# Set-up of a language-tower kernel in another order, and the split of the MLP weights in eleven parts

## What was changed

The 5 scale weights and the 5 combination weights are loaded first, on two queues; several small loads go out on ScalarE's queue. VectorE starts the levels, takes the softmax in between and finishes the levels after the reduction. ScalarE forms the arguments (three multiplications for each block of positions), ordered so that the 448 columns that are reduced modulo 2 pi lie together; the other 320 are left as they are. The blocks follow each other through reduction, sine, absolute value and cosine. GpSimd makes six diagonal matrices of the coefficients, and TensorE sums over the scales with them, twelve f32 products of 128 columns a block. The split of wqkv and wo on ScalarE comes last in the set-up. The f16 parts of w1 and w2 are made in eleven parts: 256 columns in step 4, 384 in each of the steps 5 to 14. The diff, cut to its core:

```diff
+        FIRST_PART, HIDDEN_PARTS, PART = 4, 10, 384
+
+        def hidden_part(t):
+
+            rest = W1 + HC * D - HIDDEN_PARTS * PART
+            return slice(0, rest) if isinstance(t, int) else ds(t * PART + (rest - (FIRST_PART + 1) * PART), PART)
...
-        w1_hl = carve("hw", [2, DC, HC * P], F16)
-        w2_hl = carve("hw", [2, HC, D], F16)
+        W1 = DC * HC * P
+        w_hl = carve("hw", [2, W1 + HC * D], F16)
+        w1_hl = [w_hl[:, hl, 0:W1].rearrange("p (c n) -> p c n", c=DC) for hl in range(2)]
+        w2_hl = [w_hl[:, hl, W1:].rearrange("p (c n) -> p c n", c=HC) for hl in range(2)]
...
+            load(small[:, SW:SW + 5], scale_w.unsqueeze(0).to_broadcast([P, 5]), "small_in")
+            load(fr, freqs.rearrange("s h -> (s h)").unsqueeze(0).to_broadcast([P, NS * HALF]), "freqs_in")
             load(tok16[:, :], x, "tok16_in")
-            load(cols[:, :], columns, "small_in")
-            load(fr, freqs.rearrange("s h -> (s h)").unsqueeze(0).to_broadcast([P, NS * HALF]), "small_in")
-            load(fadj, freq_adj.unsqueeze(0).to_broadcast([P, HALF]), "small_in")
-            load(small[:, SW:SW + 5], scale_w.unsqueeze(0).to_broadcast([P, 5]), "small_in")
-            load(small[:, CW:CW + 5], comb_w.unsqueeze(0).to_broadcast([P, 5]), "small_in")
-            load(small[:, CLIP:CLIP + 1], clip_x.unsqueeze(0).to_broadcast([P, 1]), "small_in")
-            load(small[:, CLIP + 1:CLIP + 2], clip_down.unsqueeze(0).to_broadcast([P, 1]), "small_in")
...
             load(w_qkv_raw, wqkvT.rearrange("(c p) n -> p c n", p=P), "wqkv_in")
-            sp.wait_ge(sem("lev_ready"), 1)
-            sp.dma_start(lev_dram, lev_i[:, :]).then_inc(sem("lev_out"), 16)
-            sp.wait_ge(sem("proj_zero"), 1)
+            sp.wait_ge(sem("zeros"), 5)
...
             load(b1_c[:, :], b1, "bias_in")
+            load(tokb[:, 0, 0, :], x[0:1, :].to_broadcast([P, S]), "tok_in0")
+            load(tokb[0:LV, 0, 1, :], x[0:1, :].to_broadcast([LV, S]), "tok_in0")
+            sp.wait_ge(sem("parts"), PARTS["levels"])
+            load(lev_dram, lev_i[:, :], "lev_out")
             sp.wait_ge(sem("lev_out"), 16)
+            load(tokb[LV:P, 0, 1, :], lev_dram[0:1, :].to_broadcast([P - LV, S]), "tok_in0")
...
-            pe.wait_ge(sem("tab_in"), 80)
+            pe.wait_ge(sem("prec_in"), 32)
             pe.matmul(bank1[0][:, 0:D], op_sb[0:7, :], prec_raw[0:7, :], start=True, stop=True
                       ).then_inc(sem("prec_mm"), 1)
+            pe.wait_ge(sem("diag_c"), NS)
+            for k in range(NT):
+                pe.wait_ge(sem("sines"), 2 * k + 2)
+                for n in range(NS):
+                    for half in range(2):
+                        at = n if half == 0 else (NS + 1 + n if n < NS - 1 else NS)
+                        mm = pe.matmul(bank2[k][:, half * HALF:(half + 1) * HALF], diag_c[:, n, :], sc[:, k, at, :],
+                                       start=(n == 0 and half == 0), stop=(n == NS - 1 and half == 1))
+                mm.then_inc(sem("pos_sum"), 1)
...
-            act.wait_ge(sem("softmax_in"), 1)
-            A(small[:, SW:SW + 12], small[:, SW:SW + 12], ACT.Exp).then_inc(sem("softmax_exp"), 1)
+            act.dma_start(small[:, CW:CW + 5], comb_w.unsqueeze(0).to_broadcast([P, 5])).then_inc(sem("small_in"), 16)
+            act.dma_start(cols[:, :], columns).then_inc(sem("freqs_in"), 16)
+            act.dma_start(fadj, freq_adj.unsqueeze(0).to_broadcast([P, HALF])).then_inc(sem("freqs_in"), 16)
+            for at, src in ((CLIP, clip_x), (CLIP + 1, clip_down)):
+                act.dma_start(small[:, at:at + 1], src.unsqueeze(0).to_broadcast([P, 1])).then_inc(sem("clip_in"), 16)
+            act.wait_ge(sem("parts"), PARTS["softmax"])
+            A(small[:, SW:SW + 10], small[:, SW:SW + 10], ACT.Exp).then_inc(sem("softmax_exp"), 1)
+            act.wait_ge(sem("freqs_in"), 48)
+            act.wait_ge(sem("parts"), PARTS["freqs"])
+            for k in range(NT):
+                av = arg[:, k, :].rearrange("p (a e) -> p a e", e=QUARTER)
+                for dst, src in ((av[:, 0:NS], fr[:, :, 0:QUARTER]), (av[:, NS:NS + 1], fr[:, NS - 1:NS, QUARTER:HALF]),
+                                 (av[:, NS + 1:2 * NS], fr[:, 0:NS - 1, QUARTER:HALF])):
+                    A(dst, src, ACT.Identity, scale=cols[:, k:k + 1]).then_inc(sem("arg"), 1)
+            A(small[:, 63:64], cols[:, 5:6], ACT.Sin)
+            scv = sc.rearrange("p t s (h e) -> p t (s h) e", e=2)
+            for k in range(NT):
+                act.wait_ge(sem("arg"), 3 * k + 3)
+                act.wait_ge(sem("sin_arg"), SIN_STEPS // NT * (k + 1))
+                A(scv[:, k, :, 0], arg[:, k, :], ACT.Sin).then_inc(sem("sines"), 1)
+                A(turns[:, k, :], arg[:, k, :], ACT.Abs).then_inc(sem("cos_arg"), 1)
+                act.wait_ge(sem("cos_arg"), k + 1)
+                A(scv[:, k, :, 1], turns[:, k, :], ACT.Sin, scale=-1.0, bias=cols[:, 4:5]).then_inc(sem("sines"), 1)
+                if k == 0:
+                    act.wait_ge(sem("prec_mm"), 1)
+                    act.wait_ge(sem("parts"), PARTS["scales"])
+                    A(prec_s, bank1[0][:, 0:D], ACT.Identity, scale=small[:, KPRE:KPRE + 1]).then_inc(sem("tab_hi"), 1)
+                    act.wait_ge(sem("tab_in"), 48)
+                    A(tab_hl[:, 0, 1], raw_tab[:, 1, :], ACT.Identity, scale=small[:, KB:KB + 1]).then_inc(sem("tab_hi"), 1)
+            act.wait_ge(sem("clip_in"), 32)
+            A(small[:, CLIP:CLIP + 2], small[:, CLIP:CLIP + 2], ACT.Exp, scale=-1.0).then_inc(sem("softmax_exp"), 1)
+            act.wait_ge(sem("parts"), PARTS["table"])
+            A(tab_hl[:, 0, 0], raw_tab[:, 0, :], ACT.Copy).then_inc(sem("tab_hi"), 1)
+            for k in range(NT):
+                act.wait_ge(sem("pos_sum"), k + 1)
+                A(pos_hl[:, 0, k], bank2[k][:, 0:D], ACT.Copy).then_inc(sem("pos_hi"), 1)
             act.wait_ge(sem("wqkv_in"), 16)
             A(wqkv_hl[:, 0], w_qkv_raw, ACT.Copy, scale=WEIGHT_UP).then_inc(sem("weights_hi"), 1)
             act.wait_ge(sem("wo_in"), 16)
             A(wo_hl[:, 0], w_o_raw, ACT.Copy, scale=WEIGHT_UP).then_inc(sem("weights_hi"), 1)
...
-                if isinstance(t, int) and t == 1:
+                if not isinstance(t, int) or t == FIRST_PART:
                     act.wait_ge(sem("hidden_in"), 32)
-                    for hl, raw in ((w1_hl, w1_raw), (w2_hl, w2_raw)):
-                        A(hl[:, 0], raw, ACT.Copy, scale=WEIGHT_UP).then_inc(sem("weights_hi"), 1)
+                    A(w_hl[:, 0, hidden_part(t)], w_raw[:, hidden_part(t)], ACT.Copy, scale=WEIGHT_UP
+                      ).then_inc(sem("weights_hi"), 1)
...
-            dve.wait_ge(sem("small_in"), 7 * 16)
+
+            dve.wait_ge(sem("small_in"), 2 * 16)
             wv = small[:, SW:SW + 10].rearrange("p (a b) -> p a b", a=2)
             link(dve.tensor_reduce(small[:, MX:MX + 2], wv, AX.X, ALU.max))
-            link(TS(small[:, CLIP:CLIP + 2], small[:, CLIP:CLIP + 2], -1.0, None, ALU.mult))
-            named(TT(wv, wv, small[:, MX:MX + 2].unsqueeze(2).to_broadcast([P, 2, 5]), ALU.subtract), "softmax_in")
-
-            link(TT(fr[:, NS - 1, :], fr[:, NS - 1, :], fadj, ALU.mult))
-            frv = fr.rearrange("p s h -> p (s h)")
-            for k in range(NT):
-                ins = TS(arg[:, k, :], frv, cols[:, k:k + 1], None, ALU.mult)
-            link(ins)
+            named(TT(wv, wv, small[:, MX:MX + 2].unsqueeze(2).to_broadcast([P, 2, 5]), ALU.subtract), "parts")
+
+            link(STT(out=lev_acc[:, 3, :], in0=tok16[:, :], scalar=41.0, in1=lev_acc[:, 2, :], op0=ALU.is_equal, op1=ALU.subtract))
+            dve.wait_ge(sem("freqs_in"), 48)
+            named(TT(fr[:, NS - 1, :], fr[:, NS - 1, :], fadj, ALU.mult), "parts")
...
+            dve.wait_ge(sem("softmax_exp"), 1)
+            link(dve.tensor_reduce(small[:, SUM:SUM + 2], wv, AX.X, ALU.add))
+            link(dve.reciprocal(small[:, SUM:SUM + 2], small[:, SUM:SUM + 2]))
+            link(TT(wv, wv, small[:, SUM:SUM + 2].unsqueeze(2).to_broadcast([P, 2, 5]), ALU.mult))
+            TS(small[:, COEF + 5:COEF + 6], small[:, CW:CW + 1], TABLE_UP, None, ALU.mult)
+            named(TS(small[:, COEF:COEF + 5], small[:, SW:SW + 5], small[:, CW + 3:CW + 4], 0.1 * TABLE_UP, ALU.mult, ALU.mult),
+                  "parts")
 
...
-            for step in reduction:
-                for k in range(NT):
-                    after(dve, "sin_arg", count - 1)
-                    step(arg[:, k, :], turns[:, k, :]).then_inc(sem("sin_arg"), 1)
+            for k in range(NT):
+                dve.wait_ge(sem("arg"), 3 * k + 3)
+                for step in reduction:
+                    after(dve, "sin_arg", count)
+                    step(arg[:, k, 0:HOT], turns[:, k, 0:HOT]).then_inc(sem("sin_arg"), 1)
                     count += 1
             assert count == SIN_STEPS
 
...
```

(120 more changed lines are left out.)

## The program it belongs to

```python
pe = interleave_sincos(pos[None, :, None] / scales[:, None, None] * div)      # 5 scales
multiscale = einsum('k,ksd->sd', softmax(scale_weights), pe) * 0.1
adaptive = interleave_sincos(pos[:, None] * (base * 1.25 * freq_adjust))
cw = softmax(comb_weights)
h = cw[0]*adaptive + cw[1]*precedence + cw[2]*hierarchy + cw[3]*multiscale + cw[4]*symbol_table[tok]
# levels (for hierarchy): a scan over the tokens, +1 on an opening bracket, -1 on a closing one, kept in 0..3
h = h + attention_and_mlp(layernorm(h))      # linear attention, then gelu(x @ w1.T + b1) @ w2.T
h = h + quantized_gated_mlp(layernorm(h))
```

## Baseline

| | before |
|---|---|
| time, median of 3 runs | 594.12 us |
| profiled execution: its time, its span | 593.93 us, 592.1 us |
| busy: TensorE, VectorE, ScalarE, GpSimd | 475.5, 501.1, 379.1, 280.5 us |
| end of the set-up (last VectorE instruction of it) | 30.64 us |
| span 0 to 31 us: VectorE busy, ScalarE busy, TensorE busy | 24.73, 10.86, 1.22 us |
| span 31 to 48 us: TensorE busy, VectorE busy, granted TensorE clock | 11.62, 8.03 us, 0.80 |
| mean granted TensorE clock of the span | 0.953 |

### Its profile

How to read it: one execution, slowest core, us unless ns; L and a number is a source line. 1 busy time by engine, 2 the same in 40 slices (tenths; PEclk the granted TensorE clock), 3 DMA queues, 4 the chain that set the end, 5 groups by cost and what they waited for, 6 DMA issues and landing times.

```text
span 592.1 us, 15533 instructions
## 1 busy us (share of the span) xinstructions
PE 475.5 (80%) x5927; PEld 377.5 (64%) x5932; DVE 501.1 (85%) x1083; ACT 379.1 (64%) x573; POOL 280.5 (47%) x247
## 2 busy tenths in 40 slices
PE   0056998888888888878998999999999247785786
PEld 0045787777777777767887988888988123332343
DVE  8747799999999999886668999999998839999697
ACT  1617887777777777775644657654643447774992
POOL 2001356666666666677375665676665412220000
PEclk9978999999999999997999999999999669999599
DMA  5250100000000100000032000000100000000134
GB/s 138 66 177 19 20 20 21 23 20 22 20 20 19 48 7 2 3 11 25 4 113 99 19 19 24 32 19 20 37 1 2 0 0 2 0 0 0 37 106 142
DMA packets 17456, 20.08 MB, mean 34 GB/s; under 512 B 2389, under 2 KB 14466, under 8 KB 17410
## 3 DMA queue, kind: packets, MB, share of 16 engines
q1 hardware_dynamic: 17410, 19.46, 10.3%
HBM read 11.05 MB, written 4.21 MB: 26 GB/s over the span
## 4 chain that ended last, share of the span: by engine, by line
PE 27%; issue 25%; DVE 24%; POOL 10%; ACT 9%; SPq 2%; DMA 2%; DVEq 1%; POOLq 0%; ACTq 0%
PE bank L414 17%; POOL rstd L1452 4%; POOL work L1473 2%; DVE work L1121 2%; ACT work L748 2%; SPq L323 2%; PE bank L486 2%; DVE x_all L1311 2%; PE bank L696 2%; DVE stats L1175 2%; DVE work L1223 1%; POOL hid_w L1531 1%; DMA work<-x_all 1%; PE bank L465 1%; DVE stats L1273 1%
## 5 line engine op out<-in xcount | busy, mean ns | idle before, releaser
L1452 POOL TENSOR_TENSOR rstd<-veps,mhalf 128x2 f32<-128x2 f32 x64 | 53.2, 840 | 95.2 <-DVE veps L1209 55.3
L858 ACT ACTIVATE work<-bank,b_c 128x256 f32<-128x256 f32 x128 | 52.5, 469 | 65.6 <-PE bank L414 65.6
L1121 DVE SCALAR_TENSOR_TENSOR work<-work,bank 128x1024 f32<-128x1024 f32 x64 | 76.5, 1216 | 16.4 <-ACT work L756 14.4
L414 PE MATMUL bank<-work,hid_w 128*128 128x256 f16 x768 | 86.5, 273 | 2.9 <-DVE work L1320 2.0
L414 PE MATMUL bank<-hid_w,work 128*128 128x256 f16 x768 | 86.3, 273 | 0.0
L414 PEld LDWEIGHTS bank<-work,hid_w 128*128 128x128 f16 x768 | 74.7, 98 | 12.8 <-DVE work L1320 3.2
L414 PEld LDWEIGHTS bank<-hid_w,work 128*128 128x128 f16 x768 | 75.1, 98 | 8.6
L756 ACT ACTIVATE work<-bank,cols 128x1024 f32<-128x1024 f32 x32 | 33.9, 1111 | 32.0 <-PE bank L531 32.0
L414 PE MATMUL bank<-work,wqkv_hl 128*128 128x256 f16 x384 | 49.6, 282 | 4.7 <-DVE work L1142 4.7
L414 PEld LDWEIGHTS bank<-work,wqkv_hl 128*128 128x128 f16 x384 | 37.4, 101 | 15.3 <-DVE work L1142 5.1
L1493 POOL TENSOR_TENSOR work<-work 128x1024 f16<-128x1024 f32 x16 | 34.1, 2130 | 26.7 <-ACT work L762 26.7
(11 more groups left out here) (214 smaller groups left out, 1146.6 us busy)
## 6 DMA issues: line engine op xcount, KB each, us to landing
work<-x_all SPq DMA_DIRECT2D x16, 256.0 KB, 2.4
out_h<-x_all SPq DMA_DIRECT2D x7, 512.0 KB, 2.9
tokb<-in_x SPq DMA_DIRECT2D x16, 128.0 KB
tokb<-in_x SPq DMA_DIRECT2D x16, 122.0 KB
x_all<-in_w1T SPq DMA_DIRECT2D x1, 1024.0 KB, 4.9
x_all<-in_w2T SPq DMA_DIRECT2D x1, 1024.0 KB, 7.4
h_all<-in_wqkvT SPq DMA_DIRECT2D x1, 768.0 KB, 7.6
work<-in_w_down SPq DMA_DIRECT2D x1, 704.0 KB, 7.1
```

The source lines that it names most:

```text
L414: mm = pe.matmul(dst, lhs[a], rhs[b], start=first and n == 0, stop=last and n == 2)
L858: A(hid[k][:, g, :], bank2[k][:, g * S:(g + 1) * S], ACT.Gelu, scale=1.0 / WEIGHT_UP, bias=b1_c[:, c:c + 1]).then_inc(sem("gelu"), 1)
L1121: STT(out=f, in0=f, scalar=1.0, in1=bank2[k][:, :], op0=ALU.min, op1=ALU.max).then_inc(sem(name), 1)
L1452: pool.tensor_tensor(rstd[:, (n - 1) % 2, :], veps[:, (n - 1) % 2, :], mhalf[:, :], ALU.pow).then_inc(sem(f"rstd{n}"), 1)
```

## Timing with the edit

New time over old: 1.0402, so slower.

The changed kernel takes 617.75 us (615.52 to 622.43, 4 runs) against 594.14 us before (592.59 to 596.9, 4 runs): ratio 1.0402, 95% interval 1.0331 to 1.0474. It is slower by about 24 us where 10 us of gain were forecast. The profiled executions have spans of 613.4 and 592.1 us.

The account below looks back on a forecast made before the run. VectorE, then ScalarE's sines, was taken to bound the set-up, and VectorE, busy 72.22 of 80 us, mid-attention. 594.1 - 9 (set-up) - 5.5 (step 1) + 4 (steps 4 to 14) = 583.6; predicted 583.5 us, range 579 to 588.

Parts of the forecast that it names:

- The same work comes back in steps 4 to 14: Steps 4 to 14: MLP weight split adds about 0.35 to 0.5 us a step on VectorE; 4 us added in all.
- The busy share: Mid-attention: VectorE busy 72.22 of 80 us, the rest mostly issue, so most added work lengthens the steps; 4 us added.
- Step 1: Step 1: without the MLP weight split on ScalarE (3.70 us) and VectorE (4.62 us), transposes wait less; 5.5 us gained.
- Set-up: Set-up before the first sequence: reordered reduction and sines, sums moved to TensorE; end from 30.6 to 21.5 us, 9 gained.
- The strongest way to end slower: Loop parts with computed addresses delay exponentials and VectorE over 1.3 us a step, set-up gains half: 598 us; slower 0.03.

## Afterwards

### Why the prediction was wrong

The main cause: splitting the MLP weights in eleven parts cost 32.9 us in steps 4 to 14, because each part stopped VectorE about 3.0 us a step, 1.23 us for ScalarE's high part and then until GpSimd's 2.13 us subtraction was done. Against the 9.91 us gained ahead of these steps, that made the kernel 23.6 us slower (617.75 after 594.14 us). With only ScalarE's part moved earlier in its step the kernel took 588.38 us instead of 617.75 us.

- **The step that failed: "The same work comes back in steps 4 to 14, about 0.35 to 0.5 us a step on VectorE", 4 us in all.** The instruction itself does take 0.55 us where nothing is in its way. What was priced was its work; its two waits were not. It was put last in VectorE's step and needed a result that ScalarE also wrote last in its step, so VectorE, the engine with the least idle time, stood 1.23 us in each of ten steps and 0.88 us in the first, 13.2 us in all. When it was let go, GpSimd was already at work on a subtraction released by the copy just before the high part on ScalarE, and VectorE's instruction, with both inputs in SBUF, got done only 0.41 us behind GpSimd's end. With GpSimd's instruction cut from 1,024 to 16 columns it fell from 1.94 to 0.56 us, and the kernel from 617.75 to 602.3 us (one run).
- **The wait behind GpSimd could have been read in the trace before.** There a VectorE instruction on 128x2 elements took 0.15 us at one place, with GpSimd idle, and 1.14 us at another; the long one began at 131.38 us, while a GpSimd instruction ran from 131.23 to 132.50 us, and ended with it at 132.52 us:

```profile
127.76 0.15 DVE L1204 SCALAR_TENSOR_TENSOR nmr<-mv,rstd 128x2 f32<-128x2 f32 x1
...
131.23 1.27 POOL L1484 TENSOR_TENSOR x_all<-work,beta_r 128x512 f32 x1
...
131.38 1.14 DVE L1218 SCALAR_TENSOR_TENSOR nmr<-mv,rstd 128x2 f32<-128x2 f32 x1 [0.42 <-POOL rstd L1452]
```

  The Trainium skill, page "SBUF — State Buffer", section "Who interferes with whom", says that a VectorE instruction with two SBUF inputs contends with a GpSimd instruction that reads SBUF, and, in its section "Summary: rules for kernel authors", that the second one to issue fully blocks until the first finishes. The trace agrees: 1.94 us beside GpSimd, 0.56 us without.
- **The busy share misled.** VectorE's 72.22 of 80 us in mid-attention was taken to mean that added work costs at most itself, with the rest "mostly issue". That reading was wrong: of the 7.8 us in which VectorE idled there, 4.2 us were waits for ScalarE and 2.5 us waits for GpSimd. The busy time itself holds blocked time like the 1.14 us above, and the cost of an added instruction was set by when its inputs and GpSimd were ready, over five times its own length. Where it met neither wait, with ScalarE's part early, it cost 0.29 us a step.
- **Step 1, 5.5 us forecast: nearly right.** This was the gain from taking the split of the MLP weights out of step 1. From the set-up's end to the second sequence's key exponentials the path shortened by 9.91 - 3.83 = 6.1 us (the lead at that point less the set-up's own). With the new set-up and the split put back whole in step 1 it shortened by (66.77 - 61.67) - 3.7 = 1.4 us, so the split was worth some 4.7 us of it. Most of the rest came before the split's place and was not forecast: TensorE's first twelve products after the set-up took 1.47 us (from 27.61 us on) instead of 2.72 us (from 31.44 us on), at a granted clock of 1.00 in both.
- **Set-up, 9 us forecast: right in direction, mis-sized.** It ended 3.8 us earlier. ScalarE was to form the arguments of the sines from 6 us on; it was 8.31 us. By the trace, not by an experiment, that is because the tokens, now the third load, landed 4.2 us after their issue and not 1.7 us, and VectorE's list begins with them. That and small delays moved the end of the sines from 17.3 to 20.7 us. The sums on TensorE then ended at 25.6 us: GpSimd began the diagonal matrices only at 13.69 us, though the coefficients were written at 9.14 us, took 4.09 us for six, and the first block's products took 5.1 us where at most 3.4 us were forecast, so that the second block stood behind them. This is why the forecast fails even without the two waits: with ScalarE's part early the kernel took 588.38 us, about 5 us above the 583.5 us forecast, and the set-up gained 5.2 us less than its 9 us.
- **The strongest way to end slower** was priced at over 1.3 us a step, for parts in a loop with computed addresses that hold up the exponentials and VectorE. The place was right, the reason was not: the low part took 0.55 us with the same computed addresses once its input was early.

Shown are the place, the two waits and their shares. What keeps GpSimd from starting the diagonal matrices for 4.5 us was not tried; the profile names no releaser there.

### What to carry to other kernels

Work that is spread over a loop is cheap only if each piece finds its inputs ready and its partner engines idle at the place where it is put; price the wait for the producer in that step's order, not the work alone. Before placing an instruction with two SBUF inputs on VectorE, look at what GpSimd runs in that moment. The same eleven parts cost 32.9 us or 3.2 us, by the place of one ScalarE instruction, and even at 3.2 us the kernel was no faster than with the split left whole in one step (588.38 and 588.44 us).

### What the runs showed of the hardware

- A VectorE instruction with two SBUF inputs that met a GpSimd instruction was shown as busy for the whole time: 2.15 us for 256 columns, and no row of its waits names GpSimd. The eleven low parts of the weights on VectorE ended 0.3 to 0.4 us behind GpSimd's end.
- A VectorE instruction that reads one input from PSUM was not held: before the change one of 128x512 took its 0.68 us from 136.17 us on, in the middle of GpSimd's subtraction (135.47 to 137.60 us).
- A VectorE instruction with a single SBUF input was longer beside GpSimd too: before the change a comparison of 128x256 took 0.91 us from 129.78 us on, while GpSimd multiplied until 130.55 us; the shortest of its kind took 0.34 us.
- The same load of the 16 KB of tokens landed 1.7 us after its issue as the first of the queue and 4.2 us as the third, behind loads of 2.5 KB and 384 KB to all partitions.
- Of 48 passes of f32 products of 128 columns on TensorE, the first block's half took 5.1 us and the second 2.7 us, at a granted clock of 1.00 in both stretches; why is not shown.
